# Attention of layer 0: softmax scale applied after the output projection, per head

### What does this kernel compute?

```python
q = (ln @ Wq + bq) * DH ** -0.5
k, v = jnp.split(kv_input @ Wkv + bkv, 2, axis=-1)
attn = jax.nn.softmax(jnp.einsum('bhid,bhjd->bhij', q, k), axis=-1)
out = jnp.einsum('bhij,bhjd->bhid', attn, v)          # per head
x = x + jnp.tanh(g_xattn[0]) * (out.reshape(b, -1, INNER) @ Wo + bo)
```

### What was edited?

The product of values with unnormalised probabilities is split into high and low as it leaves PSUM, with the values' bias no longer added to it. The output projection of one head at a time follows, and DVE adds it to x_acc with the inverse row sum as the scale of each query. The gate tanh(g) is folded into Wo and the values' bias goes through Wo once, during set-up, into the constant row. "out" moves from the first quarter of every second step to the end of every step. The initialisation of x_acc moves into the third quarter of a batch's second step.

```diff
 def plan(b, hp, par):
+    n = 8 * b + 2 * hp + par
     soon = hp == 3 and b < B - 1
+    fin = [FIN] if n else []
+    outs = some("out", 0, 1) if n else []
     if par == 0:
-        return [some("qk", 0, 1), [] if known(b, 0) and known(hp, 0) else [FIN], some("qk", 2) + some("v", 0, 1),
-                some("v", 2, 3) + (some("pro", *PRO[:2]) if soon else [])]
-    out = [] if known(b, 0) and known(hp, 0) else some("out", 0, 1)
+        return [some("qk", 0, 1), fin, some("qk", 2) + some("v", 0, 1), some("v", 2, 3) + outs + (some("pro", *PRO[:2]) if soon else [])]
     if hp == 3 and b == B - 1:
-        return [out, [FIN], [], []]
-    return [out + (some("pro", *PRO[2:]) if soon else []), [FIN], some("qk", 0, 1), some("qk", 2)]
+        return [[], fin, [], outs]
+    return [some("pro", *PRO[2:]) if soon else [], fin, some("qk", 0, 1), some("qk", 2) + outs]
...
 # ACT, for FIN
-                    a(inv_row[:], src, ACT.Copy).then_inc(inv_row_done, 1)
+                    a(oT[0][:, 1 - par], src, ACT.Copy).then_inc(hi_done, 1)
...
-            def finish_o(n, par, u):
-                a(oT[0][:, par, :], o_norm[:], ACT.Identity, bias=v_bias[:]).then_inc(o_hi, 1)
...
 # DVE, for "out"
-                    part = flat(x_acc[:, 2 * j:2 * j + 2, :])
-                    ve.scalar_tensor_tensor(part, src, tg[:, 0:1], part, ALU.mult, ALU.add).then_inc(pj_out, 1)
+                    for t in range(2):
+                        tile = x_acc[:, 2 * j + t]
+                        last = ve.scalar_tensor_tensor(tile, src[:, t * D:(t + 1) * D], inv_sum[:, 1 - par, 2 * j + t:2 * j + t + 1], tile, ALU.mult, ALU.add)
+                    last.then_inc(pj_out, 1)
 # DVE, for FIN
-                    ve.tensor_tensor(o_norm[:], pj[:, 1 - bank, :], inv_row[:], ALU.mult).then_inc(pj_out, 2)
+                    lo(oT[1][:, 1 - par], src, oT[0][:, 1 - par]).then_inc(pj_out, 1)
...
-            def o_low(n, par):
-                lo(oT[1][:, par, :], o_norm[:], oT[0][:, par, :], v_bias[:]).then_inc(o_lo, 1)
...
 # PE, in finish
-                for qt in range(TB):
-                    last = t.matmul(pj[:, bank, qt * P:(qt + 1) * P], inv_sum[:, par, qt:qt + 1].to_broadcast([P, P]),
-                                    ident[:], is_transpose=True)
-                last.then_inc(pj_full, 1)
...
 # PE, for "out"
-                        for head in range(2):
-                            h = 2 * (hp - 1) + head if not known(hp, 0) else H0 - 2 + head
-                            q = slice(tt * P, (tt + 1) * P)
-                            last = mm3(t, dst[:, (tt % 2) * D:(tt % 2) * D + D], oT[0][:, head, q], oT[1][:, head, q],
-                                       pick(wo[0][:], h), pick(wo[1][:], h), head == 0, head == 1)
+                        q = slice(tt * P, (tt + 1) * P)
+                        last = mm3(t, dst[:, (tt % 2) * D:(tt % 2) * D + D], oT[0][:, 1 - par, q], oT[1][:, 1 - par, q],
+                                   wo[0][:, (n - 1) % H0], wo[1][:, (n - 1) % H0], True, True)
...
 # PE, set-up: the values' bias through Wo
+            for h in range(H0):
+                last = t.matmul(ps_t[:, 0, 0:D], bias[:, h, 2:3].to_broadcast([P, P]), prob[:, 2 + h // 4, h % 4 * D:(h % 4 + 1) * D], start=h == 0, stop=h == H0 - 1)
+            last.then_inc(bias_row, 1)
```

More of the change, by code:

```diff
@@ L83, in layer0_attention @@
         qk_bias = sb("qk_bias", [P, 2, 2])
-        v_bias = sb("v_bias", [P, 1])
         tbo = sb("tbo", [P, D])
@@ L106, in layer0_attention @@
         pT = [sb("pT_hi", [P, KT0, S], F32R), sb("pT_lo", [P, KT0, S], F32R)]
-        inv_row = sb("inv_row", [P, S])
-        o_norm = sb("o_norm", [P, S])
         oT = [sb("oT_hi", [P, 2, S], F32R), sb("oT_lo", [P, 2, S], F32R)]
@@ L123, in layer0_attention @@
         qk_bias_set = sem("qk_bias_set")
-        v_bias_set = sem("v_bias_set")
         x_load = sem("x_load")
@@ L138, in layer0_attention @@
         t_out = sem("t_out")
-        inv_row_done = sem("inv_row_done")
+        bias_row = sem("bias_row")
         affine_done = sem("affine_done")
@@ L142, in layer0_attention @@
         aggr_done = sem("aggr_done")
-        o_hi = sem("o_hi")
-        o_lo = sem("o_lo")
         acc_init = sem("acc_init")
@@ L156, in layer0_attention @@
         N_CONST = 12
[L158 to L163, removed]
         def at(v4, i):
@@ L177, in some @@
                 return [(kind, j) for j in js]
+            n = 8 * b + 2 * hp + par
             soon = hp == 3 and b < B - 1
+            fin = [FIN] if n else []
+            outs = some("out", 0, 1) if n else []
             if par == 0:
-                return [some("qk", 0, 1), [] if known(b, 0) and known(hp, 0) else [FIN], some("qk", 2) + some("v", 0, 1),
-                        some("v", 2, 3) + (some("pro", *PRO[:2]) if soon else [])]
-            out = [] if known(b, 0) and known(hp, 0) else some("out", 0, 1)
+                return [some("qk", 0, 1), fin, some("qk", 2) + some("v", 0, 1), some("v", 2, 3) + outs + (some("pro", *PRO[:2]) if soon else [])]
             if hp == 3 and b == B - 1:
-                return [out, [FIN], [], []]
-            return [out + (some("pro", *PRO[2:]) if soon else []), [FIN], some("qk", 0, 1), some("qk", 2)]
+                return [[], fin, [], outs]
+            return [some("pro", *PRO[2:]) if soon else [], fin, some("qk", 0, 1), some("qk", 2) + outs]
         SCORES = ((0,), (1, 2), (3,), ())
-        def width(use):
-            return 2 if use == FIN else 1
         def highs(use):
-            return use[0] in ("qk", "v", "pro")
+            return use[0] != "out"
+        START, HIGH_START, FIN_DONE, OUT_DONE, KEYS_DONE = [7], [7], {}, {}, {0: 7}
+        for n in range(B * H0):
+            uses = sum(plan(n // 8, n % 8 // 2, n % 2), [])
+            if ("qk", 2) in uses:
+                KEYS_DONE[n + 1] = START[n] + uses.index(("qk", 2)) + 1
+            if n:
+                FIN_DONE[n - 1] = START[n] + uses.index(FIN) + 1
+                OUT_DONE[n - 1] = START[n] + uses.index(("out", 1)) + 1
+            START.append(START[n] + len(uses))
+            HIGH_START.append(HIGH_START[n] + sum(highs(use) for use in uses))
+        FIN_DONE[B * H0 - 1], OUT_DONE[B * H0 - 1] = START[-1] + 1, START[-1] + 3
         def qk_dst(part, j, par):
@@ L255, in batch @@
                 if not known(b, 0):
-                    sp.wait_ge(pj_out, pj_start(b, 0) + 11)
+                    sp.wait_ge(pj_out, OUT_DONE[8 * b - 1])
                     dma(at(x1v, b - 1), x_acc[:]).then_inc(stored, 16)
@@ L271, in _ @@
                 batch(b)
-            sp.wait_ge(pj_out, pj_start(B - 1, 3) + 17)
+            sp.wait_ge(pj_out, OUT_DONE[8 * B - 1])
             dma(x1v[:, B - 1], x_acc[:]).then_inc(stored, 16)
@@ L340, in _ @@
             a(flat(wv[0][:]), flat(prob[:, 0:2, :]), ACT.Copy).then_inc(big_hi, 1)
-            a(flat(wo[0][:]), flat(prob[:, 2:4, :]), ACT.Copy).then_inc(big_hi, 1)
+            act.wait_ge(big_hi, 1)
+            a(flat(wo[0][:]), flat(prob[:, 2:4, :]), ACT.Identity, scale=tg[:, 0:1]).then_inc(big_hi, 1)
             def use_bank(use, u, bank, n, par, b):
@@ L378, in exp @@
                   accum_out=row_sum[:, par, qt:qt + 1]).then_inc(exp_done, 1)
-            def finish_o(n, par, u):
-                act.wait_ge(pj_out, u)
-                act.wait_ge(v_bias_set, n + 1)
-                a(oT[0][:, par, :], o_norm[:], ACT.Identity, bias=v_bias[:]).then_inc(o_hi, 1)
             for i, j in enumerate(PRO):
@@ L389, in _, with step @@
                 use_bank(("qk", j), 4 + j, j % 2, -1, 1, 0)
-            def step(b, hp, par, u, bank):
+            def step(b, hp, par):
                 n = 8 * b + 2 * hp + par
-                first = known(n, 0)
+                u = START[n]
                 for q, todo in enumerate(plan(b, hp, par)):
-                    if q == 2 and not first:
-                        finish_o(n - 1, 1 - par, u)
                     if todo and todo != [FIN]:
-                        use_bank(todo[0], u, bank, n, par, b + 1)
+                        use_bank(todo[0], u, u % 2, n, par, b + 1)
                     for i, qt in enumerate(SCORES[q]):
-                        if i and not first:
-                            use_bank(FIN, u, bank, n, par, b)
+                        if i and todo == [FIN]:
+                            use_bank(FIN, u, u % 2, n, par, b)
                         exp(n, qt, par)
@@ L405, in step @@
                         if i:
-                            use_bank(use, u, bank, n, par, b + 1)
-                        u, bank = u + width(use), (bank + width(use)) % 2
+                            use_bank(use, u, u % 2, n, par, b + 1)
+                        u += 1
                     if q:
                         prob_high(n, q - 1)
-                    elif not first:
+                    elif n:
                         prob_high(n - 1, 3)
-                return u, bank
             def pair(b, hp):
```

(120 more changed lines are left out.)

### Where does the old version spend its time?

How to read it: one execution, slowest core, us unless ns; L and a number is a source line. 1 busy time by engine, 2 the same in 40 slices (tenths; PEclk the granted TensorE clock), 3 DMA queues, 4 the chain that set the end, 5 groups by cost and what they waited for, 6 DMA issues and landing times. The chain is left out here.

```text
span 3567.8 us, 48917 instructions
## 1 busy us (share of the span) xinstructions
PE 3071.5 (86%) x18332; PEld 2493.2 (70%) x18332; DVE 2185.9 (61%) x3570; ACT 1807.0 (51%) x2811; POOL 1370.2 (38%) x1016
## 2 busy tenths in 40 slices
PE   4999999999999999999548838999999764999994
PEld 3878788787878878787448824555554353999984
DVE  4766666666676766665436637777777451566654
ACT  3555555555555555554124416888888521455541
POOL 2111101010111111110243326777877526399975
PEclk9999999999999999999569968999999855999996
DMA  7101000010101000000245352333332132177743
GB/s 227 37 9 30 13 27 13 10 30 7 33 10 30 10 27 13 14 12 1 77 144 201 142 162 72 108 116 107 119 104 72 52 107 114 62 233 231 233 153 118
DMA packets 216247, 292.61 MB, mean 82 GB/s; under 512 B 19555, under 2 KB 158978, under 8 KB 216032
## 3 DMA queue, kind: packets, MB, share of 16 engines
q1 hardware_dynamic: 205536, 260.79, 23.2%
q0 software_dynamic: 10496, 28.92, 2.4%
HBM read 208.06 MB, written 81.53 MB: 81 GB/s over the span
## 5 line engine op out<-in xcount | busy, mean ns | idle before, releaser
L295 POOL TENSOR_TENSOR a_w_stage<-a_w_stage,a_consts 128x256 f32<-128x256 f32 x64 | 39.9, 624 | 1353.8 <-PE a_scores L36 1162.2
L1462 POOL TENSOR_TENSOR c_pT_lo<-c_prob,c_pT_hi 128x1024 fp32r<-128x1024 f32 x192 | 456.1, 2384 | 142.2 <-ACT c_pT_hi L1544 138.5
L377 ACT ACTIVATE a_prob<-a_scores,a_neg_max 128x1024 f32<-128x1024 f32 x256 | 285.3, 1114 | 442.1 <-DVE a_neg_max L485 441.7
L485 DVE TENSOR_REDUCE a_neg_max<-a_scores 128x1 f32<-128x1024 f32 x256 | 310.8, 1214 | 219.1 <-PE a_scores L36 217.4
L1652 DVE TENSOR_REDUCE c_neg_max<-c_max 128x2 f32<-128x1024 f32 x248 | 302.6, 1220 | 79.4 <-PE c_max L1858 79.3
L432 DVE TENSOR_TENSOR a_pT_lo<-a_probT,a_pT_hi 128x512 fp32r<-128x512 f32 x512 | 328.6, 684 | 35.1 <-ACT a_pT_hi L370 31.9
L1538 ACT ACTIVATE c_prob<-c_scores 128x1024 f32<-128x1024 f32 x256 | 261.1, 1020 | 100.0 <-PE c_scores L1869 95.0
L370 ACT ACTIVATE a_pT_hi<-a_probT 128x512 fp32r<-128x512 f32 x512 | 279.8, 600 | 63.1 <-PE a_probT L682 61.2
L682 PE MATMUL a_probT<-k_ident,a_prob 128*128 128x128 f32 x2048 | 270.3, 274 | 15.1 <-DVE a_pT_lo L432 15.1
L34 PE MATMUL m_h<-m_rT_hi,m_w_hi 128*128 128x256 f32 x880 | 259.5, 295 | 15.9 <-POOL m_w_lo L2233 8.1
L682 PEld LDWEIGHTS a_probT<-k_ident,a_prob 128*128 128x128 f32 x2048 | 232.9, 141 | 49.2 <-issue 28.4
(11 more groups left out here) (332 smaller groups left out, 8853.1 us busy)
## 6 DMA issues: line engine op xcount, KB each, us to landing
m_w_in<-L_ffn_w_in SPq DMA_DIRECT2D x117, 512.0 KB
e_w_in<-L_ffn_w_in SPq DMA_DIRECT2D x32, 1024.0 KB, 7.0
qk_dram<-c_stage SPq DMA_DIRECT2D x64, 256.0 KB
c_q_rows<-qk_dram SPq DMA_DIRECT2D x32, 512.0 KB, 4.7
c_k_rows<-qk_dram SPq DMA_DIRECT2D x32, 512.0 KB, 5.5
rows_in_dram<-a_zero SPq DMA_DIRECT2D x1, 10240.0 KB, 37.5
m_row_in<-rows_in_dram SPq DMA_DIRECT2D x39, 256.0 KB
rows_out_dram<-m_res SPq DMA_DIRECT2D x39, 256.0 KB, 4.1
```

Of the source, the lines that this page charges most:

```text
L377: a(prob[:, qt, :], ps_s[:, qt % 2, :], ACT.Exp, bias=neg_max[:, qt:qt + 1], accum_out=row_sum[:, par, qt:qt + 1]).then_inc(exp_done, 1)
L485: ve.tensor_reduce(neg_max[:, qt:qt + 1], ps_s[:, qt % 2, :], AX.X, ALU.max, negate=True).then_inc(max_done, 1)
L1462: g.tensor_tensor(flat(pT[1][:, kt - 1]), flat(prob[:, kt]), flat(pT[0][:, kt - 1]).bitcast(F32), ALU.subtract).then_inc(lo_pool, 1)
```

### How fast was the old version?

| what | value |
|---|---|
| measured, median of 3 | 3572.96 us (3571.33 to 3573.65) |
| profiled execution: its own time | 3569.86 us |
| profiled execution: span | 3567.8 us |
| whole span, busy: PE, DVE, ACT, POOL | 3071.5, 2185.9, 1807.0, 1370.2 us |
| 900 to 1100 us (inside this stage), busy: PE, DVE, ACT | 190.72, 134.70, 105.31 of 200 us |
| granted TensorE clock, 900 to 1100 us | 1.00 of full speed |

### What did the forecast say?

The prediction took PE as the bound, busy about 95% of the time. Later starts of the values' product, counting what is removed, summed to 3 us per pair of heads, 96 us for 32 pairs: 3668 us, range 3605 to 3712.

### Did it help?

Run time went up by 4.6%.

The changed kernel takes 3731.36 us (median of 8 runs, 3728.72 to 3741.48) against 3572.09 us for the kernel before (8 runs): a ratio of 1.0457, 95% interval 1.0441 to 1.0472. It is 159 us slower. The profiled execution took 3731.45 us, its span is 3729.4 us.

What follows compares the result with a forecast made beforehand.

Steps and rivals of the forecast that it cites:

- The sum of 96 us: Attention steps: the values' product starts about 1.9 us later in odd, 1.1 us in even steps; 3 us times 32 pairs.
- the removed transposes gain nothing: PE, ahead of the values' product: without the inverse transposes PE waits longer for DVE's low parts, and the product starts no sooner.
- The size of the transposes: PE, four inverse transposes per head: 32.9 us of busy time for 55 heads, so about 38 us for all 64.
- the empty first quarter of odd steps: With "out" gone, PE has only a turn and one block of scores there and idles some 2.3 us.
- the bank waits of "out": At each step's end: second half of "out" waits some 0.7 us for the last "v" bank; about 1 us in odd steps.
- ACT now also waits for the end of FIN before the third exponential, which costs little: ACT's queue: the third exponential comes only after the values' product has ended; claimed to cost little, with no figure given.
- the additions on DVE push the chain later: DVE's queue: four scaled additions stand ahead of the low parts and row maximum and delay the chain to the values' product.
- the scaled additions on DVE: DVE, after "out": four scaled additions, estimated at 0.45 us each.

### Why was the prediction wrong?

The prediction said slower, 3668 us, at most 3712 us, where 3731 us was measured. The direction held, and so did two of its mechanisms: nothing gained from the transposes, and idling in the emptied first quarter. The sum of 96 us was too small by 63 us. Two steps failed by which it fell short: it priced all waits at TensorE's full clock, where low clock cost 31 us more than before, and it priced ACT's wait for the end of the values' product at next to nothing, where it cost 21 us.

**The main cause.** What the change took from PE gained nothing, and what it changed in "out" (the output projection) made PE wait for DVE and ACT: PE idles 134 us more in this stage, and its clock falls behind such waits. Taken back one after the other, the parts add up to the 159 us:

| kernel | us | this part costs |
|---|---|---|
| the changed kernel | 3731.4 | |
| "out" back in the first quarter of odd steps | 3669.3 | 62.0: "out" at the end of each step |
| and the third exponential ahead of ACT's copy of the values' product | 3641.8 | 27.5: ACT waits for the product's end |
| and both heads summed in PSUM, two wide additions (this leaves out the scale of each query) | 3579.2 | 62.7: "out" per head, eight scaled additions |
| the kernel before | 3571.5 | 7.6: all the rest, with the inverse transposes gone |

The parts depend on each other, and the clock is inside them: of the 62.0 us about 29 are fewer stretches at half clock. Moving "out" from the first quarter of odd steps to the end of even ones cost 94 us in the kernel before; in the new form, which has it at the end of every step, its place cost 62 us; ACT's copy costs 21 us with "out" at the end of the step and 27.5 us with it at the old place. In this order placement and per-head form weigh about the same, and neither alone is the cause.

**Right: the removed transposes gain nothing.** The prediction held that PE would wait in their stead. With them gone, "out" placed and summed as before and the scale of each query left out, the kernel took 3579 us, 7.6 us more than before, and PE's wait ahead of the values' product went from 34 to 56 us. The moved initialisation of x_acc costs that kernel 9 us of PE's waits. Without these all the removed work together would have gained 1 or 2 us (an estimate; no run has it alone). The size of the transposes was overstated too: they are 0.60 us busy per head, but where nothing else held the product up it started 0.43 us after their start (950.36 to 950.79 us), 27.5 us for 64 heads and not 38.

**Right: the empty first quarter of odd steps.** Predicted were 2.3 us idle ahead of the values' product, the trace has 2.33 us. That is so in 25 of the 32 odd steps; in the seven that also prepare the next batch it is 4.0 us, where it was 1.9 us before. The move alone made the kernel before 94 us slower, 27 us of them by the clock.

**Wrong by size: the bank waits of "out".** Predicted were 0.7 us at the end of an even step and 1 us at the end of an odd one. Measured were 0.37 us at most even steps (1.02 us once in a batch), and 0.8 to 1.95 us at the odd ones. The longest come in each batch's second step, where the initialisation of x_acc stands on DVE ahead of the keys' low part. Over the stage "out" waits 62.7 us.

**Wrong: "ACT now also waits for the end of FIN before the third exponential, which costs little".** FIN is the values' product. The wait cost 21 us. ACT stood idle 6.60 us until the values' product had ended, for the last 1.6 us of it with the third maximum ready, and the copy came first even then; swapping the two instructions gave 21 us back in the changed kernel. The delay travels from the exponential to the keys' high and low parts, and PE waits for their bank: with the swap that wait fell from 64.9 to 43.8 us. The 21 us are what is left after a lower clock. With the swap the stage has 126.3 us at half clock against 88.7 us, an estimated 19 us of work.

**Left out: TensorE's clock.** The sum counted waits at full clock only. Around the end of such waits the granted clock falls to the 1.2 GHz level for 3.4 us at a time, and a matmul of 512 columns takes 0.63 us instead of 0.39 us. The stage has 88.7 us at that level against 27.3 us before, an estimated 31 us of work. With idle PE filled with useless matmuls the kernel took 3692 us, 39 us less. The Trainium skill, "TensorE: Matmul & The Clock Gate", section "Terms", reckons the penalty as the time at the low clock times the share of clock withheld. By that rule the 81.9 us of low clock that the filling took away are worth 41 us (an estimate), and the 39 us of the run agree.

**How the 63 us are made up.** The 31 us for the clock and the 21 us for ACT's order do not simply add, since with the order mended the clock fell more often. PE's own account is plainer. A sum of 96 us that takes 38 us of work off PE stands for 134 us more idle time, and 134 us more is what PE idled. So the idle total came out, by luck in part: the waits that ACT's order causes were not in it, and others were priced too high, as the 0.7 us at the end of even steps. What the sum lacked is in PE's busy time, which rose by 28 us where it was to fall by 38. Of these 66 us the clock is 31 and the overstated transposes are 10; the rest was not isolated.

**Wrong: the additions on DVE push the chain later.** The prediction let the four scaled additions delay the low parts and the row maximum behind them. In the changed kernel they delay neither: in 62 of the 63 places where they stand in this stage, DVE waits for ACT right behind them, mostly 0.19 us. They cost time only where eight of them stand together, below.

**Right by size: the scaled additions on DVE.** Predicted were 0.45 us each, an estimate for which no row was named, and four of them take 1.86 us. The forms of the additions, count | busy us, mean ns | idle before, 200 to 1600 us, before and after:
```profile
L463 DVE SCALAR_TENSOR_TENSOR a_x_acc<-a_pj,tg,a_x_acc 128x512 f32<-128x512 f32 x54 | 39.5, 741 | 4.5 <-PE a_pj L36 4.5
```
```profile
L451 DVE SCALAR_TENSOR_TENSOR a_x_acc<-a_pj,a_inv_sum,a_x_acc 128x256 f32<-128x256 f32 x200 | 87.1, 480 | 11.8 <-PE a_pj L36 3.2
```
Half the width costs 480 ns against 741 ns, so the busy time of all additions in the stage went from 47 to 111 us (56.67 and 121.06 us on x_acc, less 9.7 us for its initialisation). The Trainium skill, "VectorE: DVE Perf Modes", in its section on the errata of trn2, says that operations with a source in SBUF pay a fixed cost per instruction, so that many small tiles pay it each time. These additions read x_acc there, and by that rule these rows agree: 261 ns for 256 elements leave about 220 ns that do not shrink with the width. The eight additions of a pair take 3.7 us where two took 1.5 us. With "out" in the new form at its old place, where all eight follow each other, PE waited 50 us for them to free banks.

### What carries over to other kernels?

Before work is taken from the busiest engine, look at what it waits for just behind that work: if the wait's end is set by another engine, the removed work turns into a longer wait. Work of the busiest engine that stands across another engine's latency (maximum, exponential, split) hides it, and moving it can cost as much as its length even if no instruction is added: here 2.9 us of work per pair of heads, and 94 us for 32 pairs, 27 of them by the clock. A copy that waits for a long product belongs behind everything on its queue that is ready sooner, and idle gaps that the sum finds should be priced with the slower matmuls behind them.

### What did the runs show of the hardware?

Eleven more matmuls of 512 columns for a pair of heads made the program 39 us faster, since PE was kept busy in the 2.3 us or more that it idled in every odd step and its granted clock in the stage was 1.00 instead of 0.98. The low stretches do not follow each wait of that length. The changed kernel idles 2.25 us or more ahead of the values' product in all of its 32 odd steps. All seven waits of 4.0 us have a low stretch that begins between 0.1 us before their end and 1.2 us behind it, and so have 16 of the 25 waits of 2.25 to 2.8 us, within 0.4 us before and 1.3 us behind. Nor does less idling mean fewer of them: with the third exponential ahead of ACT's copy PE idled 21 us less in the stage and had 126.3 us at half clock instead of 88.7 us.
